# Weight quantisation inside the correlation loop, blanking in the FFN stage, stores issued by the sync engine, and row sums taken by ScalarE's copy

### What does this kernel compute?

```python
def _L0_xattn_ref(queries, keys, values, Wq, bq, ..., n_heads):
    ...                                   # q, k, v = linear layers
    corr = irfft(rfft(q) * conj(rfft(k))) # correlation over all lags
    mean_value = corr.mean(axis=(1, 2))   # (batch, lag)
    _, index = jax.lax.top_k(mean_value.mean(axis=0), top_k)   # top_k = 5
    tmp_corr = softmax(mean_value[:, index])
    # out = sum of v rolled by the chosen lags, weighted; then @ Wo.T + bo
def fp4_quant_dequant(x):                 # blocks of 16 along the last axis
    scale = max(|xb|) / 6, at least 1e-12
    idx = searchsorted(_MID, |xb / scale|)
    return _GRID[idx] * sign(xb) * scale
def _L0_ffn_ref(x, w_gate, w_up, w_down): # each linear layer quantises x and w
    h = silu(fp4_linear(x, w_gate)) * fp4_linear(x, w_up)
    return fp4_linear(h, w_down)
x = x + _L0_xattn_ref(_layernorm(x), ctx, ctx, ...)
x = x + _L0_ffn_ref(_layernorm(x), ...)   # weights 704 x 256, 704 x 256, 256 x 704
x = x + _L1_xattn_ref(_layernorm(x), ctx, ctx)   # window attention
x = x + _L1_ffn_ref(_layernorm(x), ...)          # 8 experts, 2 for each row
```

### What was edited?

Five things move. The FFN weights are quantised inside the correlation loop, an eighth of them in every pair of batches: VectorE scales in the first batch of the pair and stretches in the second, and GpSimd settles after the pair. The sync engine issues the correlation's stores as well as its loads, and behind each stored lag row a load of the same rows with the skew. ScalarE copies the transposed x in two halves with a running sum, in place of VectorE's row sums. The lag stage has no quantisation; it takes the weights' transposes and the first loads of x and the projected context. The blanking is done in the FFN stage by the sync engine, with larger pieces. Cut to its core:

```diff
-            def _(act):
-                act.wait_ge(blanks, 2)
-                for q in range(4):
-                    rows = table[q * (ROWS // 4) * P:(q + 1) * (ROWS // 4) * P]
-                    act.dma_start(rows.rearrange("(a p) o -> p a o", p=P), unused[:]).then_inc(k.blanked, 16)
-                act.dma_start(x3n[B * S:B * S + P], blank[:]).then_inc(k.blanked, 16)
-                act.dma_start(out[B * S:B * S + P], blank[:, 0:D]).then_inc(k.blanked, 16)
-                act.wait_ge(k.blanked, 16 * 6)
 
             @block.vector
             def _(dve):
...
+        w_val, w_unit, w_tmp = (sb("a_w_" + n, [P, GU + DN, BLK]) for n in ("val", "unit", "tmp"))
+        gu_groups = k.gu[:].rearrange("p j c (g k) -> p (j c g) k", k=BLK)
+        dn_groups = k.dn[:].rearrange("p c (g k) -> p (c g) k", k=BLK)
+
+        def weight_parts(i):
+
+            return ((gu_groups[:, bass.ds(i * GU, GU)], slice(0, GU)), (dn_groups[:, bass.ds(i * DN, DN)], slice(GU, GU + DN)))
         ps_x = psum("a_ps_x", [P, CH, S])
         ps_c = psum("a_ps_c", [P, CH, S])
         ps_g = psum("a_ps_g", [P, CH, S])
...
+                    sp.dma_start(xt[:, p], x[bass.ds(n, 1)].rearrange("b (t p) d -> p (b t) d", p=P)).then_inc(ld_x[p], 16)
+                    sp.wait_ge(cT_done, n + 1)
+                    sp.dma_start(ct[:, p], ctx_in[bass.ds(n, 1)].rearrange("b (t p) d -> p (b t) d", p=P)).then_inc(ld_c[p], 16)
+                    sp.wait_ge(k_rest, n + 1)
+                    sp.sem_inc(k.seen, 1)
+                    sp.dma_start(ck[:, p].rearrange("p h t -> p (h t)"),
+                                 ctx_heads[p * P:(p + 1) * P, bass.ds(i * (TT * S), TT * S)]).then_inc(ld_k[p], 16)
+
+                def store_keys(n, i, p):
+                    sp.wait_ge(k_low, n + 1)
+                    sp.sem_inc(k.seen, 1)
+                    sp.dma_start(k_parts[:, p * P:(p + 1) * P, bass.ds(i * (TT * S), TT * S)].rearrange("s e c -> e s c"),
+                                 kp[:, p].rearrange("p s h t -> p s (h t)")).then_inc(st_k[p], 16)
+
+                def store_out(n, i, p):
+                    sp.wait_ge(y_out, n + 2)
+                    sp.sem_inc(k.seen, 1)
+                    sp.dma_start(lag_rows[bass.ds(n, 1)].rearrange("b p j -> p (b j)"), y[:, p]).then_inc(st_y[p], 16)
+                    sp.wait_ge(v_out, n + 2)
+                    sp.sem_inc(k.seen, 1)
+                    sp.dma_start(ctx_vo[bass.ds(n, 1)].rearrange("b (t p) d -> p (b t) d", p=P), vo[:, p]).then_inc(st_v[p], 16)
+
+                def skewed(n, i, p):
+                    sp.wait_ge(st_y[p], i * 16 + 16)
+                    sp.sem_inc(k.seen, 1)
+                    sp.dma_start(k.rows[:, bass.ds(n, 1)].rearrange("p b s -> p (b s)"),
+                                 bass.AP(tensor=lag_rows.tensor, offset=n * (P * (S + P)), ap=[[S + P + 1, P], [1, S]])).then_inc(k.rows_in, 16)
+
+                for n in range(4):
+                    load_in(n, n // 2, n % 2)
+                    if n == 3:
+                        store_keys(0, 0, 0)
+                        store_out(0, 0, 0)
+                with sp.Fori(0, B // 2 - 2) as i:
                     for p in range(2):
-                        n = i * 2 + p
-                        sp.wait_ge(xn_ready, n + 1)
-                        sp.dma_start(xt[:, p], x[bass.ds(n, 1)].rearrange("b (t p) d -> p (b t) d", p=P)).then_inc(ld_x[p], 16)
-                        sp.wait_ge(cT_done, n + 1)
-                        sp.dma_start(ct[:, p], ctx_in[bass.ds(n, 1)].rearrange("b (t p) d -> p (b t) d", p=P)).then_inc(ld_c[p], 16)
-                        sp.wait_ge(k_rest, n + 1)
-                        sp.sem_inc(k.seen, 1)
-                        sp.dma_start(ck[:, p].rearrange("p h t -> p (h t)"),
-                                     ctx_heads[p * P:(p + 1) * P, bass.ds(i * (TT * S), TT * S)]).then_inc(ld_k[p], 16)
+                        load_in(i * 2 + 4 + p, i + 2, p)
+                        store_keys(i * 2 + 1 + p, i + p, 1 - p)
+                        store_out(i * 2 + 1 + p, i + p, 1 - p)
+                        skewed(i * 2 + p, i, p)
+                for n in range(B - 3, B):
+                    store_keys(n, n // 2, n % 2)
+                    store_out(n, n // 2, n % 2)
+                    skewed(n - 1, (n - 1) // 2, (n - 1) % 2)
+                skewed(B - 1, B // 2 - 1, 1)
+                for p in range(2):
+                    sp.wait_ge(st_v[p], 16 * (B // 2))
+                    sp.wait_ge(st_k[p], 16 * (B // 2))
 
             @block.gpsimd
             def _(pool):
@@ -327,33 +318,27 @@
                     pool.sem_inc(taken, 1)
                     nc.gpsimd.tensor_tensor(ckres[:, p], ck[:, p], kp[:, p, 0], ALU.subtract).then_inc(k_rest, 1)
 
-                def low(i, n, p):
+                def low(n, p):
                     pool.wait_ge(k_mid, n + 1)
                     pool.sem_inc(taken, 1)
                     nc.gpsimd.tensor_tensor(kp[:, p, 2], ckres[:, p], kp[:, p, 1], ALU.subtract).then_inc(k_low, 1)
-                    pool.wait_ge(k_low, n + 1)
+
+                def settle_weights(i):
+                    pool.wait_ge(w_stretched, i + 1)
                     pool.sem_inc(taken, 1)
-                    pool.dma_start(k_parts[:, p * P:(p + 1) * P, bass.ds(i * (TT * S), TT * S)].rearrange("s e c -> e s c"),
-                                   kp[:, p].rearrange("p s h t -> p s (h t)")).then_inc(st_k[p], 16)
+                    nc.gpsimd.tensor_tensor(w_val[:], w_tmp[:], w_unit[:], ALU.subtract)
+                    pool.drain()
+                    for part, at in weight_parts(i):
+                        m = nc.gpsimd.tensor_tensor(part, w_val[:, at], w_scale[:, at].unsqueeze(2).to_broadcast([P, at.stop - at.start, BLK]),
+                                                    ALU.mult)
+                    m.then_inc(k.w_settled, 1)
 
                 pool.sem_inc(k_rest, 2)
-                pool.sem_inc(stored, 2)
                 with pool.Fori(0, B // 2) as i:
                     for p in range(2):
-                        n = i * 2 + p
-                        rest(n, p)
-                        pool.wait_ge(y_out, n + 2)
-                        pool.sem_inc(taken, 1)
-                        pool.dma_start(lag_rows[bass.ds(n, 1)].rearrange("b p j -> p (b j)"), y[:, p]).then_inc(st_dma[p], 16)
-                        pool.wait_ge(v_out, n + 2)
-                        pool.sem_inc(taken, 1)
-                        pool.dma_start(ctx_vo[bass.ds(n, 1)].rearrange("b (t p) d -> p (b t) d", p=P), vo[:, p]).then_inc(st_dma[p], 16)
-                        low(i, n, p)
-                        pool.wait_ge(st_dma[p], i * 32 + 32)
-                        pool.sem_inc(stored, 1)
-                for p in range(2):
-                    pool.wait_ge(st_k[p], 16 * (B // 2))
-                    pool.sem_inc(taken, 1)
+                        rest(i * 2 + p, p)
+                        low(i * 2 + p, p)
+                    settle_weights(i)
 
             @block.scalar
             def _(act):
...
+                    for c in range(CH):
+                        m = nc.scalar.activation(xnT[:, p, c], ps_x[:, c], ACT.Copy, accum_out=k.xsum[:, c, bass.ds(n, 1)])
+                    m.then_inc(xT_out, 1)
 
                 def step(i, p, n):
...
+                def scale_weights(i):
+
+                    after(dve, k.w_settled, i)
+                    dve.sem_inc(w_scaled, 1)
+                    for part, at in weight_parts(i):
+                        nc.vector.tensor_reduce(w_amax[:, at], part, X, ALU.max, apply_absolute_value=True)
+                    dve.drain()
+                    nc.vector.tensor_scalar(w_scale[:], w_amax[:], 1.0 / 6.0, 1e-12, ALU.mult, ALU.max)
+                    dve.drain()
+                    nc.vector.reciprocal(w_inv[:], w_scale[:])
+                    dve.drain()
+                    nc.vector.tensor_scalar(w_inv[:], w_inv[:], TIES_DOWN, None, ALU.mult)
+                    dve.drain()
+                    for part, at in weight_parts(i):
+                        nc.vector.tensor_tensor(w_val[:, at], part, w_inv[:, at].unsqueeze(2).to_broadcast([P, at.stop - at.start, BLK]),
+                                                ALU.mult)
+
+                def stretch_weights():
+
+                    dve.drain()
+                    nc.vector.tensor_scalar(w_unit[:].bitcast(I32), w_val[:].bitcast(I32), EXPONENT, None, ALU.bitwise_and)
+                    dve.drain()
+                    nc.vector.tensor_scalar(w_unit[:], w_unit[:], 1.0, ROUND_HALF, ALU.max, ALU.mult)
+                    dve.drain()
+                    nc.vector.tensor_tensor(w_tmp[:], w_val[:], w_unit[:], ALU.add).then_inc(w_stretched, 1)
+
                 def step(i, p, n):
-
-                    dve.wait_ge(xT_out, n + 1)
-                    nc.vector.tensor_reduce(k.xsum[:, :, bass.ds(n, 1)], xnT[:, p], X, ALU.add)
                     dve.wait_ge(g_done, n + 1)
```

(153 more changed lines are left out.)

45 lines of the change are left out of this document (8 added, 37 removed).

### Where does the old version spend its time?

The page is one execution under the profiler, slowest core; times in us unless marked ns, Lnnn a source line. Parts: engine busy times, 40 slices in busy tenths (PEclk is TensorE's granted clock), DMA queues, the critical chain, the costliest instruction groups (busy, mean ns, idle before and its releaser), DMA issues. The chain is left out here.

```text
span 1370.2 us, 24498 instructions
## 1 busy us (share of the span) xinstructions
PE 1111.4 (81%) x6053; PEld 765.6 (56%) x6054; DVE 796.5 (58%) x1905; ACT 438.6 (32%) x820; POOL 771.1 (56%) x995
## 2 busy tenths in 40 slices
PE   2688830789999999944999999999725999999995
PEld 2576610456666666622565566655423677777773
DVE  1456565488888888744778878787432223323221
ACT  0343300222222222111655556654401233323221
POOL 1255632176566666632566788787752566555553
PEclk8699975899999999975999999999956999999997
DMA  8466521211111110013565566655101444343332
GB/s 152 128 222 204 197 91 45 48 47 43 26 46 43 26 46 0 0 51 92 133 147 143 146 177 171 150 137 154 59 20 32 66 68 64 62 62 62 62 62 31
DMA packets 140984, 120.50 MB, mean 88 GB/s; under 512 B 61329, under 2 KB 124818, under 8 KB 140930
## 3 DMA queue, kind: packets, MB, share of 16 engines
q1 hardware_dynamic: 78690, 75.31, 21.2%
q0 software_dynamic: 22848, 33.48, 11.9%
q10 hardware_dynamic: 39392, 11.08, 3.9%
HBM read 78.68 MB, written 40.73 MB: 87 GB/s over the span
## 5 line engine op out<-in xcount | busy, mean ns | idle before, releaser
L1394 DVE TENSOR_REDUCE c_negmax<-c_ps_s 128x2 f32<-128x512 f32 x256 | 164.4, 682 | 43.6 <-PE c_ps_s L1621 43.0
L1955 PE MATMUL e_ps_h<-w,e_xT 128*128 x568 | 182.9, 465 | 1.5 <-ACT e_xT L1853 1.5
L925 PE MATMUL f_ps_h<-guT,b_qT 128*128 128x352 f32 x512 | 163.7, 474 | 3.8 <-ACT b_qT L772 3.7
L1357 ACT ACTIVATE c_probs<-c_ps_t 128x1024 f32<-128x1024 f32 x128 | 131.1, 1025 | 107.2 <-PE c_ps_t L1633 106.0
L1830 POOL DMA_INDIRECT out_dram<-e_y,e_row x71 | 112.1, 1578 | 66.8 <-DVE e_y L1896 35.3
L1646 PE MATMUL c_ps_o<-c_probs,c_va 128*32 128x256 f32 x1024 | 122.2, 385 | 11.8 <-POOL c_probs L1174 11.8
L1955 PEld LDWEIGHTS e_ps_h<-w,e_xT 128*128 128x128 f32 x568 | 103.3, 192 | 48.6 <-issue 3.9
L925 PEld LDWEIGHTS f_ps_h<-guT,b_qT 128*128 128x128 f32 x512 | 97.7, 196 | 58.4 <-issue 10.1
L1824 POOL DMA_INDIRECT e_x<-x3n,e_idx x71 | 69.8, 983 | 85.4 <-DVE e_idx L1902 78.5
L936 PE MATMUL f_ps_d<-dnT,f_hqT 128*128 128x256 f32 (+1 forms) x384 | 97.2, 396 | 18.5 <-DVE x L843 16.5
L1972 PE MATMUL e_ps_y<-w,e_gT 128*128 (+1 forms) x426 | 105.6, 384 | 5.2 <-DVE e_y L1896 5.2
(11 more groups left out here) (297 smaller groups left out, 2145.6 us busy)
## 6 DMA issues: line engine op xcount, KB each, us to landing
k_parts<-a_kp POOLq DMA_DIRECT2D x16, 384.0 KB, 3.0
c_kst<-k_parts SPq DMA_DIRECT2D x32, 192.0 KB
q_parts<-c_qp SPq DMA_DIRECT2D x16, 384.0 KB, 9.1
c_qst<-q_parts SPq DMA_DIRECT2D x32, 192.0 KB
w<-in_L_ffn_w_dram ACTq DMA_DIRECT2D x8, 704.0 KB, 5.2
a_x<-in_x_dram SPq DMA_DIRECT2D x16, 256.0 KB, 4.2
a_ctx<-in_ctx_dram SPq DMA_DIRECT2D x16, 256.0 KB, 4.7
a_ck<-in_ctx_heads_dram SPq DMA_DIRECT2D x16, 256.0 KB, 3.2
```

The lines of the kernel that those rows point to most:

```text
L925: a = nc.tensor.matmul(ps_h[:, q, 0:HALF], qT[:, p, t, c], k.guT[:, c, q * HALF:(q + 1) * HALF], start=(c == 0), stop=(c == CH - 1))
L1357: nc.scalar.activation(probs[:, g % 4], ps_t[:].rearrange("p h (t s) -> p h t s", t=TT), ACT.Exp).then_inc(exp_done, 1)
L1394: nc.vector.tensor_reduce(negmax[:, h], ps_s[:, j].rearrange("p (t s) -> p t s", t=TT), X, ALU.max, negate=True).then_inc(max_done, 1)
L1955: m = nc.tensor.matmul(ps_h[:, p, q, 0:EF], xT[:, p, c], w1[:, bass.ds(off + (c * 2 * EF + q * EF), EF)], start=(c == 0), stop=(c == CH - 1))
```

### How long did it take before?

| what | value |
|---|---|
| measured time, median of 3 | 1368.02 us (1366.96 to 1370.53) |
| profiled execution, its own time | 1371.83 us |
| its span | 1370.2 us |
| busy in the span: PE, DVE, ACT, POOL | 81%, 58%, 32%, 56% |
| weight stage | 0 to 38.99 us |
| correlation, 16 batches | 38.99 to 181.7 us |
| in it, 100 to 160 us: PE busy, DVE, POOL | 50.7, 36.8, 34.2 us of 60 |
| in it, two copies of ps_y one batch apart | 126.55 and 135.25 us; the one before at 120.11 |
| lags | 181.7 to 231.1 us |
| TensorE's sums over the lag rows | 190.20 to 201.48 us |
| x, context and mix loads of the FFN stage issued | from 231.14 us |
| quantising one weight matrix of 128x1536, its eight DVE operations | 1.75, 0.21, 0.75, 0.21, 1.76, 0.96, 0.96, 1.76 us |
| row sums of the correlation, DVE, each of 16 | 0.67 us |

### Faster or slower?

The kernel now needs 3.6% less time.

The changed kernel takes 1318.92 us (median of 4, 1311.5 to 1321.59) against 1367.49 us before (median of 4): a ratio of 0.9637, 95% interval 0.9591 to 0.9683, or 48.6 us less. The profiled execution took 1318.34 us.

A forecast was written before the change was run, and what follows sets the result against it. The prediction took three stretches of the first 249 us to be set by waiting, not by TensorE. Gains of 17 + 6 + 23 + 3 + 2 = 51 us gave 1317 us, range 1300 to 1335 us.

The forecast's parts named there:

- The correlation was to get 6 us shorter: Correlation loop, 16 batches: period down from about 7.7 to 7.3 us as x comes earlier, a gain of 6 us.
- VectorE's added work: Correlation loop: VectorE receives the quantisation, some 25 us in sum, less 10 us of row sums.
- That VectorE and GpSimd disturb each other: Correlation loop: quantising on VectorE and settling on GpSimd disturb each other; a 0.2 us scale operation took 1.94 beside GpSimd.
- Taking the quantisation out from ahead of the mean was to bring 14 us: Lag stage: with the quantisation gone, the mean can follow TensorE's sums at once, a gain of 14 us.
- the earlier rows 9 us: Lag stage: with skewed rows loaded batch by batch, the sums start near the stage's beginning, a gain of some 9 us.
- The forecast's strongest way to the other side: Correlation loop: blocking and queued transfers make a batch 11 us, about 1376 us in all; chance of slower 0.03.
- The blanking was to bring 17 us: Weight stage: the correlation no longer waits for the blanking to land, about 17 us; nothing charged in the FFN stage.
- The FFN's head was to bring 5 us: After the lags: loading only the mix there saves 3 us, and the transposes taken ahead 2 us.
- The row sums: Correlation loop: 10 us of row sums leave VectorE, set against the quantisation it receives.

### Why the sum came right, and which of its steps were wrong

The time, 1318.9 us against a forecast of 1317, lay inside the range. But the terms did not all come right, and two large misses cancelled. The main cause of the measured gain of 48.6 us is that the sync engine issues the correlation's stores (21.6 us); next is the blanking's move (13.6 us). The quantisation's move into the loop gains nothing in total: of the 24.7 us that it gains in the lag stage it costs 19.4 us in the loop. The two misses: the 15 batches of the loop got 2.7 us longer where 6 us less were forecast, and the correlation's end, of which the forecast said nothing, got 8.0 us shorter (10.8 to 2.8 us). That they cancel, and the sum fits, is luck.

**The correlation was to get 6 us shorter although it took in the quantisation.** This step failed. It got 2.7 us longer (111.1 to 113.7 us for 15 batches, 7.41 to 7.58 us a batch). The start was read wrong: the forecast took 7.7 us a batch, and the profile before has 7.41, so that even its 7.3 us would have been a gain of 2 us. The term that was mis-sized is VectorE's added work, put at 25 us, three times the eight operations on one matrix without GpSimd beside them. In the kernel before, the three matrices took VectorE 33.1 us (181.79 to 214.91 us), the operations beside GpSimd being longer. Cut into eighths and done in the loop they took 46 us: 3.06 us for a scaling, 2.70 us for a stretching, eight of each, and the trace's busy times add up to 45.9 us. With the quantisation put back into the lag stage a batch took 6.29 us, of which VectorE was free for 2.11 us, all of it ahead of its copy of ps_y, the correlation's product. The added work, 2.88 us a batch, exceeds this by 0.8 us; and VectorE's waits for x, none in that kernel, come to some 0.5 us a batch in the changed one, where GpSimd's settling holds up its subtraction and with it the sync engine's loads. Together that is the 1.29 us by which a batch is longer, 19.4 us over 15 batches, with TensorE busy 51.0 against 59.4 of 60 us. The 0.5 us is read from the trace and not from a run of its own. That VectorE and GpSimd disturb each other was forecast, and the trace has it: the last step of the stretching takes 1.63 us beside a subtraction of GpSimd, in seven of eight cases, and 0.74 us alone, in the eighth. The Trainium skill, page "SBUF — State Buffer", section "Who interferes with whom", has it that a VectorE instruction with two SBUF inputs contends with a GpSimd instruction that reads SBUF; by that rule, the trace agrees.

**Taking the quantisation out from ahead of the mean was to bring 14 us, the earlier rows 9 us.** In the lag stage the sum was right: the mean came 21.5 us sooner after the stage's start, and the five comparisons after it took 1.4 us in place of 3.8 with GpSimd idle. The two terms do not stand alone, though: with the quantisation ahead of the mean again and the rows still loaded early, the mean came 33.2 us after the stage's start, as before. The forecast missed that the gain is paid back in the loop. With the quantisation alone put back into the lag stage the kernel took 1316.6 us, against 1318.9 us with it in the loop. In the profiles it gains 24.7 us in the lag stage and costs 19.4 us in the loop; the 5 us between them do not show in the measured times. The most conspicuous part of the change is worth nothing that can be measured. Left out altogether it gave 1298.1 us.

**The stores were given no price of their own.** The forecast saw that the loads of x stood behind GpSimd and GpSimd behind its own stores, and gave that, net of the quantisation, 6 us. They are the main cause of the measured gain. With the quantisation in the lag stage, moving the stores from GpSimd to the sync engine took the kernel from 1338.2 to 1316.6 us: in the profiles 14.5 us in the loop (7.25 to 6.29 us a batch) and 6 us at the correlation's end. There VectorE's last operation was followed by 8.8 us (10.8 us in the kernel before), in which GpSimd issued two stores, made the last part of the keys and stored it, and that store landed; with the sync engine it is followed by 2.9 us. The end was not in the forecast at all. The Trainium skill, page "DMA: Bandwidth & Descriptors", section "Issuing engines are not separate DMA queues", says that issuing from several engines at once saves only the sequencer's time to issue. The traces of these two kernels agree in that the transfers themselves changed little, and not all one way: from issue to landing the key parts took 3.0 us from GpSimd and 3.3 us from the sync engine, the lag rows 3.7 and 3.1, the projected context 3.9 and 3.2. The gain is in what else waited behind the issuing engine: with the stores on GpSimd VectorE waited 28.5 of 60 us for x, with the sync engine not at all.

**The stores also made the quantisation in the loop possible.** With the stores alone put back on GpSimd the kernel took 1363.3 us, as slow as before, and 10.5 us a batch, because GpSimd waited for VectorE to store and VectorE for GpSimd to settle. The forecast's strongest way to the other side named 11 us a batch by such blocking. It came true only with the stores on GpSimd; the sync engine's seven transfers a batch did no harm by themselves, since TensorE was busy 59.4 of 60 us with them once the quantisation was out of the loop.

**The blanking was to bring 17 us.** Right in kind: put back alone it cost 13.6 us (1332.5 us). In the profiles the start of the correlation moved by 14.2 us, from 38.99 to 24.80 us; in the five other kernels without the blanking there it lay at 19.8 to 21.3 us, since the changed kernel's profiled execution had some four microseconds more of matrix preparation.

**The FFN's head was to bring 5 us.** It brought 6.1 us, from 19.7 to 13.6 us between the mix store and the first normalisation.

**The row sums.** The forecast counted them as 10 us of VectorE's time. With the sums back on VectorE and the quantisation back in the lag stage, the loop took 4.5 us more than with the quantisation alone put back, although VectorE had 2.1 us free in each batch for 0.67 us of sums; the measured time rose by 10.1 us, and the remainder stays open.

So of 48.6 us, the stores give 21.6 us, the blanking 13.6 us, the FFN's head 6 us by the profile, and the quantisation none; the 7 us left may be the row sums' and are not split further. The parts depend on their order: with the quantisation in the loop the stores are worth 44.4 us, without it 21.6 us.

### What carries over to other kernels?

Before work is moved into a loop's idle time, size the work as it will run there, in its pieces and beside the other engines, and the idle time as it will be once the other parts of the change have shortened the turn. Here the work was 46 us and not 25, and the shorter turn left 2.1 us free for 2.9 us of work. Then ask what TensorE waits for behind it: 0.67 us of row sums cost 0.3 us a batch although the engine had time to spare later in the same batch. Take apart a change of several parts in both orders, since one part may pay only with another: one run with a part put back alone would have given the stores the whole 44 us.

An engine that both computes for a chain and issues stores makes everything behind it wait for the stores' sources. Moving the issue to an idle sequencer was worth more here than moving the work.

### What did the runs show that was not expected?

The same 16 matmuls of the weight stage took 3.41 us in one profile and 1.91 us in another (1.84 to 2.24 us in the six others), with the granted clock read as 1.00, the level of 2.4 GHz, from 13 to 21 us in both; it moved the start of the correlation by 4.0 us. The timeline of the changed kernel, then of the one with the quantisation put back:

```profile
14.21 3.41 PE L186 MATMUL ps_w<-cols,mats 128*128 128x1 f32 x16
17.48 3.76 PE L194 MATMUL ps_w<-woT,mats 128*128 128x256 f32 x8
```

```profile
14.09 1.91 PE L230 MATMUL ps_w<-cols,mats 128*128 128x1 f32 x16
15.87 1.97 PE L238 MATMUL ps_w<-woT,mats 128*128 128x256 f32 x8
```

The instructions and operands are the same, and what differed before them is not seen in the rows. The two groups took 1.8 and 1.9 times as long in the first profile, near half the pace, and the clock column does not show it. The cause stays open.
